# Edge sorting, one-hot rows and adjacency entries in the recurrent stage, its last norms and the attention's constants in the edge stage

**Profile.** One profiled execution on the slowest core, in us unless ns is written; L12 is line 12 of the kernel. 1 busy time (PEld: TensorE's weight loads), 2 busy tenths in 40 slices (PEclk: granted clock), 3 DMA queues, 4 the chain that ended last, 5 costly groups with the idle time before them and its releaser, 6 DMA issues. The chain is left out here.

```text
span 1484.9 us, 25133 instructions
## 1 busy us (share of the span) xinstructions
PE 1324.0 (89%) x7857; PEld 1179.5 (79%) x7857; DVE 889.7 (60%) x2585; ACT 720.9 (49%) x1335; POOL 268.8 (18%) x318
## 2 busy tenths in 40 slices
PE   5799999999599999989998828777899999999997
PEld 3688888888487987877976827666699999999997
DVE  5813434343447758848747776488466676666664
ACT  2211111111146546446536513421488888888885
POOL 0044242411321000300000042144100101111011
PEclk9999999999779999999999958978999999999999
DMA  6000000000200000000000030000423233233310
GB/s 182 0 29 29 1 28 7 21 0 0 91 1 0 1 0 1 1 0 0 0 0 0 1 108 1 0 1 0 96 65 74 66 78 71 68 70 77 72 47 15
DMA packets 39361, 48.55 MB, mean 33 GB/s; under 512 B 5494, under 2 KB 23420, under 8 KB 39036
## 3 DMA queue, kind: packets, MB, share of 16 engines
q1 hardware_dynamic: 39292, 47.69, 12.7%
HBM read 18.31 MB, written 4.19 MB: 15 GB/s over the span
## 5 line engine op out<-in xcount | busy, mean ns | idle before, releaser
L1861 PEld LDWEIGHTS t_banks<-t_v,t_prob 128*128 128x128 f32 x2048 | 268.2, 192 | 21.4
L1861 PE MATMUL t_banks<-t_v,t_prob 128*128 128x66 f32 x2048 | 256.3, 268 | 0.0
L1747 DVE CUSTOM_DVE_ANT_0 t_masked<-t_banks,t_mask 128x512 f32<-128x512 f32 x256 | 176.3, 690 | 90.2 <-PE t_banks L1831 89.2
L891 ACT ACTIVATE d_gates<-d_banks,d_gate_bias 128x256 f32<-128x256 f32 (+2 forms) x312 | 157.9, 565 | 23.0 <-PE d_banks L98 20.7
L1676 ACT ACTIVATE t_prob<-t_banks 128x512 f32<-128x512 f32 x256 | 152.7, 596 | 18.0 <-PE t_banks L1848 14.3
L1681 ACT COPY t_banks<-t_mask_t 128x512 f32<-128x512 f32 x256 | 151.1, 590 | 9.2 <-PE t_banks L1904 1.1
L96 PE MATMUL d_banks<-d_h_split,d_wih_split 128*128 128x256 f32 (+2 forms) x312 | 107.3, 344 | 33.4 <-DVE d_h_split L946 27.0
L1848 PE MATMUL t_banks<-t_stack 98*128 98x512 f32 x256 | 117.2, 458 | 0.0
L98 PE MATMUL d_banks<-d_h_split,d_wih_split 128*128 128x256 f32 (+2 forms) x312 | 104.9, 336 | 0.0
L97 PE MATMUL d_banks<-d_h_split,d_wih_split 128*128 128x256 f32 (+2 forms) x312 | 104.8, 336 | 0.0
L1831 PE MATMUL t_banks<-t_stack 96*128 96x512 f32 x256 | 101.6, 399 | 0.0
(11 more groups left out here) (353 smaller groups left out, 3324.0 us busy)
## 6 DMA issues: line engine op xcount, KB each, us to landing
t_stack<-t_qk SPq DMA_DIRECT2D x192, 128.0 KB, 2.4
x_all<-in_x SPq DMA_DIRECT2D x16, 256.0 KB, 5.5
xt<-in_xT SPq DMA_DIRECT2D x16, 256.0 KB, 2.6
out<-x_all SPq DMA_DIRECT2D x16, 256.0 KB, 2.3
s_adjt<-in_adjT SPq DMA_DIRECT2D x1, 1024.0 KB, 5.2
s_adj<-in_adj SPq DMA_DIRECT2D x1, 1024.0 KB, 7.9
d_at<-in_adjT SPq DMA_DIRECT2D x1, 1024.0 KB, 5.4
d_wih<-in_WihT SPq DMA_DIRECT2D x1, 1024.0 KB, 4.9
```

The source lines that it names most:

```text
L891: act.activation(gates[:, k % 2, GATE[gate], 0:columns(k)], ps[:, n % RING, 0:columns(k)], ACT.Tanh, bias=gate_b[:, p - 1, GATE[gate]:GATE ...
L1747: dve.tensor_tensor_reduce(masked[:, t % 2], ps[:, S + t % 2], mask[:, c], 1.0, -BIG, ALU.add, ALU.min, low[:, m % 4, c:c + 1]).then_inc(m ...
L1861: last = pe.matmul(ps[:, O + m % 2, 2 * q * (DH + 1):2 * (q + 1) * (DH + 1)], prob[:, m % 4, c, q * P:(q + 1) * P], v_w[:, j, c, two:two + ...
```

**Starting point.**

| | before |
|---|---|
| median of three (lowest to highest) | 1491.53 us (1486.86 to 1492.6) |
| profiled execution: time, span | 1486.77 us, 1484.9 us |
| TensorE busy | 1324.0 us (89%) |
| VectorE busy | 889.7 us (60%) |
| ScalarE busy | 720.9 us (49%) |
| GpSimd busy | 268.8 us (18%) |
| mean granted TensorE clock | 0.948 |

**Reference program.**

```python
def _L1_gnn_ref(x, adj, Wg0, bg0, Wg1, bg1, Wih, Whh, bih, bhh):
    h = relu(einsum('ts,bsh->bth', adj, x @ Wg0 + bg0))
    h = relu(einsum('ts,bsh->bth', adj, h @ Wg1 + bg1))
    for p in range(1, 5):                      # windows of p rows, an LSTM over each
        wins = h[:, :nw * p, :].reshape(Bv * nw, p, Hd)
        last = _lstm_last(Wih[p - 1], Whh[p - 1], bih[p - 1], bhh[p - 1], wins)
        h = h.at[:, arange(nw) * p + (p - 1), :].set(last.reshape(Bv, nw, Hd))
    return h
def _L2_gnn_ref(H, W_lin, W_val, a, W_out, A0, src, dst):     # 256 edges
    Xq = (H @ W_lin.T).reshape(bt, n, h, dh)
    Xv = (H @ W_val.T).reshape(bt, n, h, dh)
    e = einsum('behd,hd->beh', leaky_relu(Xq[:, src] + Xq[:, dst], 0.2), a)
    e = e + log(A0[src, dst] + 1e-8)[None, :, None]
    attn = softmax of e over the edges of each src
    Y = segment_sum(attn[..., None] * Xv[:, dst], src)
    return Y @ W_out.T
# L0: eight Euler steps with adj; L3: four-head attention masked by adj == 0
```

**Patch.** The first block of `edge_attention` is gone. Its loads, the sort and the edge weights move to the first block of `dilated`; the one-hot rows, the adjacency entries (now picked from the transposed adjacency that `dilated` already holds split) and the splits of the first four batches move into the last LSTM body. The norms of the last group, the segment marks and the attention's constants move into the first eight slots of the edge loop, as `also(t)`. A class `Held` keeps the tiles that both stages use; it lays one-hot rows and masks over tiles of the recurrent stage. `edge_x` has the same contents as the `e_x_split` of before.

```diff
-def staggered(eng, stages):
+def staggered(eng, stages, also=None):
     def slots(g, ts, first, final):
         for t in ts:
             for lag, do in stages:
                 if not (first and t < lag) and not (final and t - lag >= GB):
                     do(g, t - lag)
+            if also and not final and isinstance(g, int):
+                also(g * GB + t)
     slots(0, range(GB), True, False)
-    with eng.Fori(1, NG) as g:
+    if also:
+        slots(1, range(GB), False, False)
+    with eng.Fori(2 if also else 1, NG) as g:
...
+        self.x_s = sb("d_x_split", [P, 2, GB, C, D], F32R)
+        self.h1_s = sb("d_h1_split", [P, GB, 2, C, D], F32R)
+        self.ax_s = sb("d_ax_split", [P, GB, 2, C, P], F32R)
+        self.src_hot = part(self.x_s, 0, C * EDGES).rearrange("p (c e) -> p c e", c=C)
+        self.mask = part(self.x_s, 0, C * N).rearrange("p (c n) -> p c n", c=C)
+        self.mask_t = part(self.x_s, C * N, 2 * C * N).rearrange("p (c n) -> p c n", c=C)
+        self.gather = part(self.h1_s, 0, 2 * C * EDGES).rearrange("p (c i e) -> p c i e", c=C, i=2)
+        self.scatter = part(self.h1_s, 2 * C * EDGES, 2 * C * EDGES + EC * N).rearrange("p (c n) -> p c n", c=EC)
+        self.picked = part(self.h1_s, 2 * C * EDGES + EC * N, 2 * C * EDGES + 2 * EC * N).rearrange("p (c n) -> p c n", c=EC)
+        self.edge_x = part(self.ax_s, 0, 2 * GB * C * D).rearrange("p (h b c d) -> p h b c d", h=2, b=GB, c=C)
...
+                def rank_edges():
+                    dve.wait_ge(ends_in, 4 * 16)
+                    dve.tensor_copy(ends[:], ends_i[:])
+                    then(dve.tensor_copy(src_row[:], src_i[:]), 1)
+                    dve.tensor_copy(ends_r[:], ends[:])
+                    dve.scalar_tensor_tensor(key_row[:], src_row[:], float(EDGES), iota[:, 0:EDGES], ALU.mult, ALU.add)
+                    then(dve.scalar_tensor_tensor(key_col[:], ends[:, :, 0], float(EDGES), node[:, 0:EC],
+                                                  ALU.mult, ALU.add), 2)
+                    for c in range(EC):
+                        last = dve.tensor_scalar(less[:, c], key_row[:], key_col[:, c:c + 1], None, ALU.is_lt)
+                    then(last, 3)
+                    then(dve.tensor_reduce(rank[:], less[:], AX.X, ALU.add), 4)
+                def order_edges():
+                    for c in range(EC):
+                        dve.tensor_scalar(order[:, c], iota[:, 0:EDGES], rank[:, c:c + 1], None, ALU.is_equal)
+                    for c in range(EC):
+                        for i in range(2):
+                            last = dve.tensor_scalar(wide[:, c, i], ident[:], 0.0, ends[:, c, i:i + 1], ALU.mult, ALU.add)
+                    last.then_inc(sort_step, 1)
+                def sorted_ends():
+                    dve.wait_ge(sorted_rows, 1)
+                    dve.tensor_copy(row[:], ps[:, 1].rearrange("p (i e) -> p i e", i=2))
+                    dve.tensor_copy(col[:], ps[:, 2, 0:2 * EC].rearrange("p (c i) -> p c i", c=EC))
...
+                    if u == GB + 1:
+                        rank_edges()
+                    elif u == GB + 2:
+                        order_edges()
                 dve.wait_ge(act_hi, 2)
                 dve.tensor_tensor(wih_s[:, 1], wih[:], f(wih_s[:, 0]), ALU.subtract)
                 unit_lo(dve, 0, 2 * GB + 1)
@@ -831,6 +943,12 @@
                 dve.tensor_tensor(whh_s[:, 1], whh[:], f(whh_s[:, 0]), ALU.subtract)
                 for u in range(2 * GB + 2, OUT_STAGE):
                     unit_lo(dve, 0, u)
+                    if u == 2 * GB + 2:
+                        sorted_ends()
+                        dve.wait_ge(edge_w_in, 5 * 16)
+                        dve.tensor_scalar(held.a_blocks[:], head_mask[:], a_col[:], None, ALU.mult)
+                dve.wait_ge(w_hi, 1)
+                dve.tensor_tensor(held.w_s[:, 1], w[:], f(held.w_s[:, 0]), ALU.subtract)
...
+                    if u == 2 * GB + 1:
+                        pe.wait_ge(sort_step, 5)
+                        for i in range(2):
+                            for c in range(EC):
+                                pe.matmul(ps[:, 1, i * EDGES:(i + 1) * EDGES], wide[:, c, i], order[:, c],
+                                          start=c == 0, stop=c == EC - 1)
+                        for r in range(EC):
+                            for c in range(EC):
+                                last = pe.matmul(ps[:, 2, 2 * r:2 * r + 2], order[:, c, r * P:(r + 1) * P], ends_r[:, c],
+                                                 start=c == 0, stop=c == EC - 1)
+                        last.then_inc(sorted_rows, 1)
...
-            roots(NG - 1)
+            credit(pool, held.x_lo)
+            for b in range(GB):
+                held.x_low(pool, x, 0, b)
...
+                    if not ahead and k in UNITS_AT and UNITS_AT[k] < GB:
+                        held.x_high(act, x, 0, UNITS_AT[k])
...
+            def edge_work(i):
+                row, col, node, iota = held.row, held.col, held.node, held.iota
+                if i == 0:
+                    for c in range(C):
+                        last = dve.tensor_scalar(held.gather[:, c, 1], row[:, 1], node[:, c:c + 1], None, ALU.is_equal)
+                    last.then_inc(hots, 1)
+                elif i == 1:
+                    for c in range(C):
+                        last = dve.tensor_scalar(held.src_hot[:, c], row[:, 0], node[:, c:c + 1], None, ALU.is_equal)
+                    last.then_inc(hots, 1)
+                elif i == 2:
+                    dve.wait_ge(hots, 2)
+                    dve.tensor_tensor(held.gather[:, :, 0], f(held.src_hot), f(held.gather[:, :, 1]), ALU.add)
+                elif i == 3:
+                    for c in range(EC):
+                        last = dve.tensor_scalar(held.scatter[:, c], iota[:], col[:, c, 0:1], None, ALU.is_equal)
+                    last.then_inc(hots, 1)
+                elif i == 6:
+                    dve.wait_ge(hots, 3)
+                    dve.wait_ge(rows_picked, 1)
+                    for r in range(EC):
+                        last = dve.tensor_tensor_reduce(held.picked[:, r], ps[:, RING + r], f(held.scatter[:, r]), 1.0, 0.0,
+                                                        ALU.mult, ALU.add, held.a0[:, r:r + 1])
+                    last.then_inc(hots, 1)
+                elif i == 7:
+                    dve.wait_ge(hots, 4)
+                    dve.tensor_scalar(held.a0[:], held.a0[:], 1e-8, None, ALU.add)
...
+                    if not ahead and k in UNITS_AT:
+                        edge_work(UNITS_AT[k])
...
-                for b in range(GB + 1):
-                    if b < GB:
-                        wait(dve, turned, g, b)
-                        rows = x[:, bass.ds(g * GB + b, 1)].rearrange("p a c d -> p (a c d)")
-                        dve.scalar_tensor_tensor(rows, ps[:, b], 0.5, rows, ALU.mult, ALU.add).then_inc(norm.summed.sem, 1)
-                        if ahead:
-                            for u in TAIL[b]:
-                                unit_lo(dve, g, 4 * GB + u)
-                        else:
-                            stats(g, b)
-                    if b >= 1 and not ahead:
-                        apply(g, b - 1)
+                for b in range(GB):
+                    wait(dve, turned, g, b)
+                    rows = x[:, bass.ds(g * GB + b, 1)].rearrange("p a c d -> p (a c d)")
+                    dve.scalar_tensor_tensor(rows, ps[:, b], 0.5, rows, ALU.mult, ALU.add).then_inc(norm.summed.sem, 1)
+                    if ahead:
+                        for u in TAIL[b]:
+                            unit_lo(dve, g, 4 * GB + u)
...
+                    if not ahead and k == 16:
+                        pe.wait_ge(hots, 1)
+                        for r in range(EC):
+                            for c in range(C):
+                                for h in range(2):
+                                    last = pe.matmul(ps[:, RING + r], held.gather[:, c, 1, r * P:(r + 1) * P], at_s[:, h, c],
+                                                     start=c + h == 0, stop=(c, h) == (C - 1, 1))
+                        last.then_inc(rows_picked, 1)
...
+            @block.sync
+            def _(sp):
+                attention_load(sp, d, keep, loaded)
...
+                pool.memset(breaks[:], BIG)
+                pool.memset(inside[:, 0:1], 0.0).then_inc(edged, 1)
+                for b in range(GB):
+                    held.x_low(pool, x, 0, GB + b)
+                    held.norm.pool_root(pool, NG - 1, b)
+                with pool.Fori(1, NG - 1) as g:
                     for b in range(GB):
-                        x_low(pool, g, GB + b)
+                        held.x_low(pool, x, g, GB + b)
...
-                attention_constants(dve, keep, loaded, t_step)
-                dve.wait_ge(adj_rows, 1)
-                dve.tensor_tensor(picked[:], ps[:, Q:Q + 2], dst_hot_t[:], ALU.mult).then_inc(step, 1)
```

(185 more changed lines are left out.)

74 lines of the change are left out of this document (22 added, 52 removed).

**After the run.** Run time went down by 0.82%.

| | before | after |
|---|---|---|
| median | 1491.66 us (4 runs) | 1477.75 us (4 runs) |
| ratio | 1 | 0.9918, 95% interval 0.9895 to 0.994 |
| profiled execution: time, span | 1486.77 us, 1484.9 us | 1477.6 us, 1475.8 us |
| TensorE, VectorE, GpSimd busy | 1324.0, 889.7, 268.8 us | 1336.7, 891.4, 263.7 us |
| mean granted TensorE clock | 0.948 | 0.944 |

The kernel is 13.9 us faster by the medians, and the ratio's interval stands for a gain of 9 to 16 us: clear of noise, but under the 2% from which a change counts as faster here. One of the four executions of after ran slow, 1555.52 us at a granted clock of 0.819; the median counts it and the ratio does not.

The account below looks back on a forecast made before the run. The prediction took the seam between recurrent and edge stage to bound the kernel where the change acts. 36 us gained less 12.5 given back (2, 4.5, 4, 2) is about 24: from 1491.5 to 1467 us, range 1459 to 1477.

Parts of the forecast that it names:

- The seam, 36 us: Between recurrent and edge stage: the first gather starts 36 us earlier, near 866.7 us, with 1.2 us for the stage change.
- The set-up, 2 us: Start of the recurrent stage: the sort on VectorE, mostly in waits, its matmuls and the last split add 2 us.
- The last recurrent body, "at most 8 us, likely 4.5": Last recurrent body: added VectorE, ScalarE and TensorE work costs at most 8 us, likely 4.5, judged from a middle body's 112.
- The edge loop, 4 us and 2 us for the clock: First eight edge-loop slots: norms and constants overflow odd slots, 4 us; first gathers take the half-speed stretch, 2 us.
- The way to end slower: Added pieces delay the recurrence in full (12 us), edge-loop load waits and overflows stall TensorE 27 us: 1494 us; slower 0.02.

**Why the prediction was right in direction and too large.**

The change makes the kernel faster because it empties the seam, the stretch between the recurrent and the edge stage in which TensorE waited for VectorE's last norms, the sort and the one-hot rows. From the end of the last recurrent split to the first gather it now takes 7.8 us in place of 44.0: 36.2 us less. That the gain is 13.9 us (1491.66 to 1477.75 us) and not the 24 that were forecast is because the moved work costs 24.7 us in its new places, about twice the 12.5 that were allowed for. Of these 12.2 us too little, 6.8 are collisions with GpSimd, which the forecast did not have, 4.1 are the place of the pieces in the last recurrent body, and 1.2 are the set-up. The time lies just outside the range of 1459 to 1477 us, and "faster" was given 0.95 where the ratio is 0.9918.

- **The seam, 36 us.** It was said that the gathers would come 36 us earlier by themselves, with 1.2 us for the change of stage. Measured 36.2 us, with 1.1 us from the end of the last sum to the first gather. Right.
- **The set-up, 2 us.** The sort now stands between the graph units that start the recurrent stage. From VectorE's last split of the second unit stage to its first split for the next group it takes 24.7 us for 21.5 (420.83 to 445.53, and 420.57 to 442.09), and 24.4 to 24.8 us in every run of the changed code. 1.2 us of the 3.2 stand ahead of the block's end, where the sort's matmuls went in; 2.0 behind it, where TensorE's granted clock was 0.71 and 0.86 in two windows of 4 us that had 1.00 before. The place is right, the size 1.2 us too small; no run took it apart.
- **The last recurrent body, "at most 8 us, likely 4.5".** This step failed: 11.6 us. The bound came from a middle body, which has more busy time on each of TensorE, VectorE and ScalarE and takes 112 us for 104. But busy sums don't bound a chain in which the engines wait for each other: by one and the same cut, the third body takes 97.9 us in the changed kernel and the last one, with less work, 104.6. VectorE's pieces at steps 8, 10 and 12 cost 1.05, 1.1 and 0.8 us, nearly their length, and put at steps 4 to 6 instead they had still cost 2.2 us by step 12; only the piece at step 0 fell in a wait (3.74 us before, 2.70 with it) and was free. The sixteen adjacency matmuls at step 16 cost 3.9 us, their full length; the same matmuls ahead of step 14, in a wait of TensorE, cost nothing. VectorE's two reductions at step 18 cost their 1.3 us. With 0.5 us of lag that the body has from its start, that is 8.6 us for the pieces that were counted; the case that the prediction kept for its bad end, 12 us if every added piece delayed the recurrence in full, was nearer than its likely one.
- **GpSimd's splits.** The prediction listed what VectorE, ScalarE and TensorE get in that body and left GpSimd's four splits (5.2 us) out. They cost the other 3 us: a cast, a subtraction and a product of VectorE beside them took 1.27, 1.37 and 1.53 us for 0.29, 0.42 and 0.42. With the four splits narrowed to one column of 128, the rest of the low parts left out, the body was 2.9 us shorter; spread over the body, three of them cost the same 3 us in three other places and one, in a wait of VectorE, 0.1. By the Trainium skill ("SBUF — State Buffer", "SBUF: two separate sides") VectorE and GpSimd share one pair of SBUF ports, which whoever starts first holds for its whole instruction; on VectorE's side that goes for instructions with two inputs in SBUF or in a two-port mode. The trace agrees: each of the three is about 1 us longer beside a split of 1.3 us that had begun first, while the reductions between them, which read one operand from PSUM, took 0.68 us with the full and with the thin splits.
- **The edge loop, 4 us and 2 us for the clock.** The forecast was that norms and constants overfill VectorE in every second of the first eight slots, and that the first gathers run at the lower clock. Measured 9.9 us. 3.8 us of it is the collision again, which the forecast did not have: with GpSimd's splits of batches 4 to 11 narrowed, the last norm's row operations fell from 1.85, 2.08, 2.07 and 4.98 us to 1.1 each and the stretch by 3.8 us. The other 6.1 us are as large as the 6 that were allowed, but how they divide is not shown: the first sixteen gathers took 2.9 us more than before, yet in three runs in which they took 1.4 to 1.5 us less than that, the stretch stayed at 60.8 to 61.0 us. GpSimd's order (two splits put ahead of the last root) made no difference, 60.78 us for 60.85.
- **The sum.** 36.2 less 3.2, 11.6 and 9.9 is 11.5 us; another 0.7 us ahead of the body and 1.7 us behind the edge loop leave the spans 9.1 us apart. The medians give more, 13.9 us, because the profile of before is of a short execution. Seven later executions of the kernel before took 1487.0 us at a mean granted clock of 0.948 and up to 1492.4 us at 0.940, the longer the lower the clock. It shows in a single stretch too: four graph units with the same code took 14.3 us at 0.51 in one run and 10.2 us at 0.84 in another. What sets the clock from run to run was not tried, so a few us of any comparison of two single executions are the clock's and not the change's.
- **The way to end slower.** It was feared that VectorE would wait in the second slot for the attention's loads. It did not: its first constant follows the norm's row operations at 892.42 us without a wait.

**What to carry to other kernels.**

Work moved out of a seam into a loop that looks half idle is priced by the place, not by the busy share: look for a wait of that very engine on the chain, put the work ahead of it, and expect its full length elsewhere. Count GpSimd's SBUF work as VectorE's too where both are busy: here a split of 1.3 us that met a VectorE instruction on SBUF cost about 1 us, in one block or spread, and nothing or 0.1 us where VectorE read PSUM or waited. Before ordering the queue of an engine that is found waiting, see whether the one it waits for is full; if it is, the wait only moves.

**What was not expected of the hardware.**

One VectorE instruction can be held for nearly the whole of the GpSimd instruction beside it, however long that is, and the profile shows it as a long instruction and not as a wait. In the kernel before, one of the eight one-hot instructions took 4.62 us where its neighbours took 0.35, at 886.29 us, beside GpSimd's adjacency split of 4.49 us at 886.27 us; the change had taken that one away with the seam. A row of splits holds one instruction each: beside four of them back to back (4.96 us) the four row operations of a norm took 1.28 to 1.31 us each, 4.98 us together in place of 1.1.
